# Three border products of an alignment table move in TensorE's queue

**Profiler page.** How to read it: one execution, slowest core, us unless ns; L and a number is a source line. 1 busy time by engine, 2 the same in 40 slices (tenths; PEclk the granted TensorE clock), 3 DMA queues, 4 the chain that set the end, 5 groups by cost and what they waited for, 6 DMA issues and landing times.

```text
span 151.9 us, 3071 instructions; the slowest of 8 cores (150.6 to 151.9 us)
## 1 busy us (share of the span) xinstructions
PE 128.1 (84%) x1095; PEld 93.4 (62%) x1095; DVE 99.2 (65%) x371; ACT 60.0 (39%) x142; POOL 39.2 (26%) x110
## 2 busy tenths in 40 slices
PE   6889899999866869999888798759777786999992
PEld 1449788999655647884544466522222253999991
DVE  0684699482665866669999989854444454785552
ACT  3235274554661725538656756550000002323220
POOL 6864987886536531000000000000000001000000
PEclk9999999999999999999999999987999999699999
DMA  6499930000000000210000000000000000000001
GB/s 95 118 312 289 283 121 6 0 0 4 0 0 0 2 0 4 51 37 2 0 0 4 0 0 4 2 4 0 0 0 0 0 0 0 6 0 0 0 4 35
DMA packets 2329, 5.26 MB, mean 35 GB/s; under 512 B 978, under 2 KB 1696, under 8 KB 2058
## 3 DMA queue, kind: packets, MB, share of 16 engines
q1 hardware_dynamic: 2168, 4.81, 10.8%
q10 hardware_dynamic: 146, 0.25, 1.3%
HBM read 4.72 MB, written 0.35 MB: 33 GB/s over the span
## 4 chain that ended last, share of the span: by engine, by line
issue 46%; PE 37%; DVE 9%; ACT 2%; DMA 2%; POOL 1%; POOLq 1%; DVEq 0%
PE PS L1065 32%; DMA X<-in_x_dram 2%; PE PS L1102 2%; DVE bst L707 1%; PE PS L1174 1%; POOL PICK L499 1%; ACT XNT L511 1%; DVE mv L710 1%; PE PS L1140 1%; DVE X L860 1%; DVE QN L776 1%; POOLq L128 1%; DVE PT L717 0%; DVE qss L775 0%; PE PS L1083 0%
## 5 line engine op out<-in xcount | busy, mean ns | idle before, releaser
L1065 PE MATMUL PS<-idle 128*128 128x512 bf16 (+2 forms) x121 | 43.3, 393 | 1.5 <-POOL idle L356 1.5
L480 POOL TENSOR_TENSOR rstd<-std,less_half 128x2 f32<-128x2 f32 x5 | 3.5, 705 | 76.6 <-DVE std L713 76.6
L1065 PEld LDWEIGHTS PS<-WT,EDGE 128*64 128x64 f32 x102 | 10.0, 135 | 13.9 <-DVE WT L943 12.7
L1065 PE MATMUL PS<-WT,EDGE 128*64 128x1 f32 x102 | 13.6, 203 | 4.1 <-DVE WT L943 3.9
L961 DVE SCALAR_TENSOR_TENSOR hit<-JH,PS,FT 128x16 f32<-128x16 f32 x39 | 9.4, 241 | 11.4 <-PE PS L1065 10.4
L1065 PEld LDWEIGHTS PS<-idle 128*128 128x128 bf16 (+1 forms) x121 | 12.7, 106 | 4.9 <-issue 2.4
L943 DVE TENSOR_TENSOR_SCAN WT<-MT,PS,PT 16x65 f32<-16x65 f32 x39 | 13.5, 345 | 1.4
L941 DVE TENSOR_TENSOR MT<-WT 16x64 f32<-16x64 f32 x53 | 11.1, 209 | 4.8 <-PE PS L1065 3.6
L1065 PEld LDWEIGHTS PS<-hs,blk 128*128 128x128 f16 x39 | 3.8, 97 | 16.7 <-DVE hit L961 16.7
L1065 PE MATMUL PS<-WT,ZW 128*64 128x128 f32 (+1 forms) x108 | 12.9, 288 | 0.0
L511 ACT ACTIVATE WT<-WT 16x128 f32<-16x128 f32 (+1 forms) x27 | 8.3, 308 | 10.0 <-DVE WT L943 9.7
(11 more groups left out here) (265 smaller groups left out, 305.3 us busy)
## 6 DMA issues: line engine op xcount, KB each, us to landing
MW<-in_moe_dram SPq DMA_DIRECT2D x1, 2048.0 KB, 12.1
MW<-in_moe_dram SPq DMA_DIRECT2D x1, 1028.0 KB, 15.1
wi<-in_ffn_dram SPq DMA_DIRECT2D x1, 576.0 KB, 4.6
AR<-in_rest_dram SPq DMA_DIRECT2D x1, 258.0 KB, 2.6
X<-in_x_dram SPq DMA_DIRECT2D x2, 128.0 KB, 3.8
AF<-in_first_dram ACTq DMA_DIRECT2D x1, 243.5 KB, 4.4
cost_rows<-PT SPq DMA_DIRECT2D x2, 64.0 KB
out_dram<-XO SPq DMA_DIRECT2D x1, 128.0 KB, 1.9
```

Of the source, the lines that this page charges most:

```text
L480: G.tensor_tensor(rstd[:, n, t0:t1], std[:, n, t0:t1], less_half[:, 0:t1 - t0], ALU.pow).then_inc(done, 1)
L1065: return nc.tensor.matmul(o, l, r, start=start, stop=stop, **kw)
```

**Timings so far.**

- Time, median of 3 (lowest to highest): 153.77 us (153.37 to 154.46)
- Profiled execution: its own time: 153.57 us
- Its span, slowest core (all cores): 151.9 us (150.6 to 151.9)
- TensorE busy: 128.1 us, 84%
- VectorE busy: 99.2 us, 65%
- 57.0 to 58.5: TensorE / VectorE busy: 1.40 / 1.23 us
- 58.5 to 60.0: 1.50 / 0.62 us
- 60.0 to 61.7: 1.53 / 0.49 us
- 61.7 to 69.3: 7.31 / 5.59 us
- Granted TensorE clock in all four: 1.00

**Computes.**

```python
D = sqrt(maximum(aa + bb - 2.0 * small @ large.T, 0.0))    # 77 x 512
# table, row after row:
r = d_ij + minimum(minimum(up, left), diag)
# then a walk back from the last corner over argmin of diag, up, left,
# and the context rows on the walk are added to the tokens that they meet
```

**Patch.** The border products of waves 0, 1 and 2 are taken earlier in TensorE's program. That of wave 0 stood inside `costs(1)`, between its first and its second pair of products, and now stands right behind `cost_T(1)`, ahead of feeds 2 and 3. That of wave 1 takes its place inside `costs(1)`; it stood behind feeds 4 and 5. That of wave 2 takes the place behind feeds 4 and 5; it stood behind feeds 6 and 7, with that of wave 3, which stays there alone.

```diff
@@ -1255,7 +1255,7 @@ costs(h)
                 for g, way in ((0, c), (1, back)):
                     mm(o[g * HP:(g + 1) * HP, :], CN2[:, g * HP:(g + 1) * HP], XNT[:, way], stop=False)
                 if h:
-                    edges(0)
+                    edges(1)
                 pe.wait_ge(zsq_ok, h + 1)
                 for g, way in ((0, c), (1, back)):
                     ins = mm(o[g * HP:(g + 1) * HP, :], ones_f[:, 0:HP], XSQ[:, way], start=False)
@@ -1357,6 +1357,7 @@
             feed(0, 0, 1)
             feed(1, 0, 1).then_inc(fed_ok, 1)
             cost_T(1)
+            edges(0)
             plain(2)
             feed(2, 0, 2)
             feed(3, 0, 2).then_inc(fed_ok, 1)
@@ -1364,11 +1365,10 @@
             plain(4)
             feed(4, 0, 2)
             feed(5, 0, 2)
-            edges(1)
+            edges(2)
             plain(6)
             feed(6, 0, 2)
             feed(7, 0, 2)
-            edges(2)
             edges(3)
             plain(8)
             feed(8, 0, 2)
```

**Estimate beforehand.** The prediction took TensorE's nearly full queue to bound this stretch; 0.46 us lost in front and 0.46 us regained behind summed to 0 us, giving 153.7 us, range 152.9 to 154.5.

**Outcome.** Slower: a run takes 1.1% more time than it did.

The changed kernel takes 155.44 us, the median of 4 runs (155.22 to 156.01), against 153.87 us before: a ratio of 1.0107, 95% interval 1.0061 to 1.0153. The forecast was 153.7 us and no change. The profiled execution took 155.29 us. Executions in which the cores of one die ran longer at a lower granted clock, whatever the kernel, are left out of every median and ratio.

What follows compares the result with a forecast made beforehand.

Steps and rivals of the forecast that it cites:

- TensorE's queue bounds waves 2 to 4: VectorE idles 1.21 us before wave 4 for nearly full TensorE, whose queue was said to set the end of this stretch.
- Wave 2 gains about 0.2 us and wave 3 about 0.6 us: With the border products moved forward, wave 2 was to start about 0.2 us sooner, wave 3 about 0.6 us sooner.
- The 0.46 us that the queue loses in front are given back: Queue behind the transposes starts 0.46 us later awaiting the first scan; wave 3's border product later regains 0.46 us.
- the group of feeds that wave 4 needs opens at the same time: The group of 20 feeds opening at 60.72 was to open at about the same time, keeping wave 4 at 61.73.
- The shift that the second half's distances carry: The 0.46 us delay passes through the second half's distance products, so ScalarE's square root ends near 60.65, not 60.19.
- The sum is 0 us with errors of 0.1 to 0.2 us: Over the whole kernel, loss in front and gain behind cancel: 0 us change, with errors of 0.1 to 0.2 us.
- The way to slower: Late distance products or later stores hold the waves, the 0.46 us isn't given back: 154.2 us; slower had 4%.
- Faster is out: Faster would need the early waves' 0.6 us to reach wave 4, which the feeds forbid; over 1% faster had 4%.

**Why the prediction was wrong.**

The main cause: with the change TensorE waits 0.27 us for the first scan, right behind its transposes and 0.44 us after an idle stretch of 1.50 us, and on some cores (13 of 32 over four executions, by spans of 152.7 us or more) its clock then falls from 2.4 to 1.2 GHz for 3.4 us (on core 5 from 58.1 to 61.5 us). There it works off the fullest part of its queue, so on that core wave 4 starts 6.17 us after wave 0 instead of 4.59 us. The slowest core sets the time, and in every execution three or four had fallen: 155.44 instead of 153.87 us.

- *TensorE's queue bounds waves 2 to 4.* Right. VectorE's wait before wave 4 is still for TensorE, 1.75 us where the clock held and 2.98 us where it fell.
- *Wave 2 gains about 0.2 us and wave 3 about 0.6 us.* Right where the clock held: core 1 starts them 1.59 and 2.22 us after wave 0, against 1.72 and 2.79 us before, so 0.13 and 0.57 us sooner. On the fallen core 5 wave 3 still starts 0.19 us sooner than before.
- *The 0.46 us that the queue loses in front are given back, and the group of feeds that wave 4 needs opens at the same time.* Right where the clock held: on core 1 its products start at 60.23 us, before at 60.28; wave 4 starts 4.56 us after wave 0, before 4.59. The shift that the second half's distances carry is 0.39 us there, not 0.46: their square root ends at 60.09 instead of 59.70 us. That it takes the later moves to give it back is shown as well: with the first border product moved alone, wave 4 started 4.89 us after wave 0 on a core whose clock held. On a fallen core it fails: on core 5 the same group starts at 61.98 us.
- *The sum is 0 us with errors of 0.1 to 0.2 us.* This step failed. It took the durations at clock 1.00 for granted, so it put the clock at nothing without a reason, and priced the wait behind the transposes as a delay of the queue alone. What the runs showed in its place is a price of about 1.6 us on every core whose clock falls; a full queue that runs 3.4 us at half clock can lose 1.7 us at most. With the first border product alone moved behind the transposes the kernel took 155.40 us (ratio 1.0094, 1.0057 to 1.0131), 15 of 40 cores had fallen, and 0.30 us of its loss in the waves was order; with that one put back and the others left early 153.65 us (ratio 0.9995, 0.9968 to 1.0023).
- *The way to slower: the 0.46 us are not given back, or the later stores hold the waves, 154.2 us.* Neither happened where the clock held. The loss was of another kind and over three times that size.
- *Faster is out, because the feeds keep the early waves' gain from wave 4.* True of this order only. With the first border product put back and the other two left early, wave 4 started 4.26 us after wave 0 instead of 4.59, and the last wave was still 0.31 us sooner; the time of 153.65 us is too coarse to show it.

That with the change it is the clock and not the order is shown from both sides. With the changed order kept and 0.54 us of the earlier idle time filled with products of zeros, no core fell (0 of 80) and the kernel took 153.37 us, 0.9975 of before (0.9950 to 0.9999). With the old order and two such products left out ahead of wave 0, the wait grew from 1.50 to 1.93 us and two of eight cores fell, from 56.8 and 57.2 us, at a price of 1.5 us; where the first border product stood behind the transposes, the falls in the traces began between 57.4 and 58.4 us. And with the changed order and one product of zeros in the 0.27 us gap, the one execution of seven in which no core had fallen took 153.83 us, the others 154.76 to 155.24.

The Trainium skill, in "TensorE: Matmul & The Clock Gate", Part 1, says that TensorE's clock has two states, 1.2 and 2.4 GHz, and that the chip grants one by how busy TensorE has recently been. The traces agree: 1.00 and 0.50 are the only levels between 57 and 63 us, and the fall comes with less busy time in the stretch before it (0.64 us between 55.1 and 57.5 us with the change, 0.90 before, on core 4). Another level does occur elsewhere: with the two products of zeros left out, cores 4 to 7 stood at 0.81 late in the span. Its Part 4 says of transposes that they do not count as busy in the same way; two transposes, 0.44 us together, stand in the middle of this thin stretch, but no run here separates their share.

Busy time alone does not sort the kernels. Filling just the 0.27 us gap brought it to 0.85 us, close to the 0.90 of before, and still 10 of 56 cores fell (154.86 us). Where the work stands, or what kind it is, may matter too: there one product of 512 columns stood in place of the feeds that the old order had behind the transposes. No run separates the two, and none rules out that the last 0.05 us decide.

Nor does the wait alone say which core falls: core 1 had the same 1.50 and 0.27 us and kept its clock. One regularity is on record. In the three kernels with falls here, 25 of 128 cores had a mean clock of 0.953 to 0.955, which the traces show to be a fall near the start of the span (6 of 6 such cores). None of the 25 reached 152.7 us, and the 6 in the traces kept their clock from 57 to 63 us. Why stays open.

**What to carry to other kernels.**

Before a wait is put into the queue of TensorE, look at what stands ahead of it: behind an idle stretch, a wait of 0.27 us that costs nothing by the queue's own sum cost 1.6 us through the clock. Where filler products keep the clock up, a reordering spends from their margin; put a filler into the idle time that is there already, and read the granted clock slice by slice and core by core, since one fallen core of eight sets the time. A price read at full clock holds for a new order only as long as the new order keeps the clock.

**What the runs showed of the hardware.**

- Short idle parts came ahead of a fall: 1.50 and 0.27 us with 0.44 us of transposes between them (13 of 32 cores and 15 of 40), and 1.93 us alone (2 of 8 cores in a trace). With 1.50 us and the feeds right behind the transposes no core fell (0 of 184), nor with 0.96 and 0.27 us (0 of 80).
- Each of the eleven falls in this place that the traces hold lasted 3.4 us. Against cores of the same kernel whose clock held, they cost the waves 1.3 to 1.6 us.
- At the same program and the same waits some cores fall and others don't: three of eight in one execution, other cores in the next. The margin shows only over many executions.
- At half clock TensorE did 15 products in 2.00 us where it did 35 at full clock, mixtures from the same part of the program but not the same products; a run of 8 feed products took 1.06 instead of 0.63 us.
